# Two small reads of the first adjacency tiles at the start of a fused graph kernel

## What was changed

Ahead of b1, ScalarE issues two transfers. Each reads 64 bytes of every eighth row of one of the first two adjacency tiles (16 rows each) into a scratch buffer that nothing reads. SyncE waits for both at the end of the kernel, before its wait for the stores.

```diff
 ACT_ORDER = [
-    "b1, table 0, bias, norm 0 0, ...
+    "touch 0, touch 1, b1, table 0, bias, norm 0 0, ...
...
+        touched = sb("touched", [P // 4, 16], F32)
...
+        touch_in = sem("touch_in")
...
+            sp.wait_ge(touch_in, 32)
             sp.wait_ge(out_stored, 16 * (NC + 1))
...
+            def touch(m):
+
+                act.dma_start(touched[m * P // 8:(m + 1) * P // 8, :], adjT[0, m][0:P:8, 0:16]).then_inc(touch_in, 16)
```

More of the change, by code:

```diff
@@ L874, in _ @@
             run(ACT_ORDER, {
-                "b1": load_b1, "table": table,                 "norm": norm_apply, "relu3": input_relu,
+                "b1": load_b1, "touch": touch, "table": table,                 "norm": norm_apply, "relu3": input_relu,
                 "adj": adjacency_hi, "x2": x2_hi_part, "gather": agg_hi, "square": square,
```

## The computation

```python
h = maximum(_layernorm(x), 0.0);  x = x + gin(h, adj)        # agg = eps*h + adj @ h; RMSNorm MLP
h = maximum(_layernorm(x), 0.0);  x = x + graph_conv(h, adj) # adj @ LN(h), W_rel, W_root, relu
h = maximum(_layernorm(x), 0.0);  x = x + (adj @ (h @ W) + bias)
h = maximum(_layernorm(x), 0.0);  x = x + gated(h, adj != 0) # 5 GRU steps
return x       # x is (8, 1024, 128), adj is (8, 1024, 1024), all float32
```

## The kernel as it stood

| | |
|---|---|
| median of 3 runs | 169.21 us (168.86 to 169.43) |
| profiled execution | 168.97 us |
| its span, slowest core | 167.2 us (cores 166.6 to 167.2) |
| TensorE busy | 158.2 us, 95% of the span |
| VectorE, ScalarE, GpSimd busy | 108.5, 80.9, 63.5 us |
| share of the chain that ended last | TensorE 76%, DMA 4% |
| moved by DMA | 11.50 MB |

### Its profile

The page is one execution under the profiler, slowest core; times in us unless marked ns, Lnnn a source line. Parts: engine busy times, 40 slices in busy tenths (PEclk is TensorE's granted clock), DMA queues, the critical chain, the costliest instruction groups (busy, mean ns, idle before and its releaser), DMA issues.

```text
span 167.2 us, 2354 instructions; the slowest of 8 cores (166.6 to 167.2 us)
## 1 busy us (share of the span) xinstructions
PE 158.2 (95%) x738; PEld 106.1 (63%) x738; DVE 108.5 (65%) x293; ACT 80.9 (48%) x155; POOL 63.5 (38%) x91
## 2 busy tenths in 40 slices
PE   6989999999999999999999999999999999999962
PEld 6845688796545556565557754875487558674950
DVE  6859386999994878558755743565257515842694
ACT  4567386986451363205045542673176217621860
POOL 1620316442360045934741652256025603560330
PEclk9999999999999999999999999999999999999996
DMA  5999995950000430000000000000000000000003
GB/s 156 246 312 316 322 338 189 276 193 0 4 0 0 116 137 0 2 0 4 0 0 0 0 0 4 0 0 0 0 0 0 6 0 2 0 0 4 0 0 125
DMA packets 5056, 11.50 MB, mean 69 GB/s; under 512 B 562, under 2 KB 1074, under 8 KB 5044
## 3 DMA queue, kind: packets, MB, share of 16 engines
q1 hardware_dynamic: 5040, 11.35, 21.9%
q10 hardware_dynamic: 4, 0.00, 0.0%
HBM read 10.83 MB, written 0.52 MB: 68 GB/s over the span
## 4 chain that ended last, share of the span: by engine, by line
PE 76%; DVE 6%; DMA 4%; ACT 4%; POOL 3%; issue 2%; SPq 1%; POOLq 0%; DVEq 0%; ACTq 0%
PE bank L611 21%; PE bank L486 16%; PE bank L425 7%; PE bank L421 7%; PE bank L422 7%; PE bank L429 5%; DMA adj_raw<-in_adjT 4%; PE bank L452 2%; POOL h_lo L1206 2%; DVE h L1087 1%; PE bank L534 1%; PE bank L591 1%; PE bank L531 1%; PE bank L530 1%; PE bank L443 1%
## 5 line engine op out<-in xcount | busy, mean ns | idle before, releaser
L1189 POOL TENSOR_TENSOR gru_work<-gru_work,h 128x512 f32<-128x512 f32 (+1 forms) x11 | 13.1, 1196 | 33.9 <-ACT gru_work L835 33.9
L1149 POOL TENSOR_TENSOR rstd<-vareps,neghalf 128x2 f32<-128x2 f32 x20 | 14.1, 713 | 24.4 <-DVE vareps L939 15.1
L611 PE MATMUL bank<-edges,gn_hi 128*128 128x512 fp8e4 x80 | 20.6, 380 | 0.2
L611 PE MATMUL bank<-edges,gn_lo 128*128 128x512 fp8e4 x80 | 20.5, 379 | 0.0
L1053 DVE SCALAR_TENSOR_TENSOR s_lo<-bank,s_hi 128x512 fp32r<-128x512 f32 x10 | 6.9, 692 | 17.7 <-ACT s_hi L814 17.7
L486 PE MATMUL bank<-adj_raw,cb 128*128 128x512 f32 x36 | 16.5, 594 | 0.0
L814 ACT ACTIVATE s_hi<-bank 128x512 fp32r<-128x512 f32 x10 | 6.0, 598 | 17.9 <-PE bank L611 17.9
L486 PE MATMUL bank<-adj_raw,h 128*128 128x512 f32 x32 | 14.6, 592 | 0.0
L421 PE MATMUL bank<-h_hi,w_hi 128*128 128x512 f32 (+1 forms) x35 | 14.5, 414 | 0.0
L611 PEld LDWEIGHTS bank<-edges,gn_lo 128*128 128x128 f16 x80 | 7.8, 98 | 9.4
L421 PE MATMUL bank<-s_hi,w_hi 128*128 128x512 f32 (+1 forms) x33 | 13.5, 411 | 0.0
(11 more groups left out here) (133 smaller groups left out, 358.1 us busy)
## 6 DMA issues: line engine op xcount, KB each, us to landing
adj_raw<-in_adjT SPq DMA_DIRECT2D x16, 256.0 KB, 8.4
rows<-in_adj SPq DMA_DIRECT2D x8, 512.0 KB, 9.2
gru_work<-in_weights SPq DMA_DIRECT2D x1, 704.0 KB, 7.9
gru_work<-in_weights SPq DMA_DIRECT2D x2, 256.0 KB, 9.7
x_and_cols<-in_x SPq DMA_DIRECT2D x1, 266.0 KB, 2.7
x_and_cols<-in_x SPq DMA_DIRECT2D x1, 256.0 KB, 3.1
rms_b<-in_rms SPq DMA_DIRECT2D x1, 256.0 KB, 8.9
out<-x_and_cols SPq DMA_DIRECT2D x1, 256.0 KB, 2.1
```

The lines of the kernel that those rows point to most:

```text
L611: last = pe.matmul(P_S[c][:, :], piece[:, m, :], edges[:, m, half(c)], start=(a == 0 and m == 0 and piece is gn_hi), stop=(a == 1 and m == ...
L1149: pool.tensor_tensor(rstd[j][:, ts], vareps[j][:, ts], neghalf[:, ts], ALU.pow).then_inc(rstd_done[j], 1)
L1189: pool.tensor_tensor(z_t[:, c, within(q)], z_t[:, c, within(q)], h[:, ending(c, q)], ALU.mult).then_inc(old_part_done, 1)
```

## Forecast, written ahead of the run

The prediction took the adjacency tile stream to set the first eleven microseconds, with TensorE nearly gapless after. 169.21 us less 0.7 us, with the later b1 hidden, gave 168.5 us, range 167.8 to 169.6 us (8 in 10).

## On the chip

The edit cost 1.0% of the run time.

The changed kernel took 171.08 us (median of 6 runs, 169.59 to 171.52), the kernel before 168.99 us in 6 runs beside it (168.59 to 169.43). The ratio is 1.0104 with a 95% interval of [1.0079, 1.0129]: slower by about one per cent, above the stated range. The profiled execution is the fastest of the six: 169.59 us, with a span of 167.7 us, against 168.97 us and 167.2 us before. In some executions, of the kernel before as well (3 of 15 in a later set), two or more cores end some 5 us later or more at a granted clock of 0.949 or lower; the ratios leave these out, and where one of them is all there is, no ratio stands.

A forecast was written before the change was run, and what follows sets the result against it.

The forecast's parts named there:

- b1, the table load and the bias copy move later by 0.73 us, and that this is hidden: Kernel start: two extra issues move the bias copy from 3.63 to 4.36 us, hidden since the first tile frees its reader at 7.14 us.
- the dip in the stream at 4 to 6 us: Adjacency stream after x: 174 and 143 GB/s against 328, about 1.03 us lost to first-touch waits, 0.7 us of it recoverable.
- what comes off this stretch reaches the end nearly whole: First eleven microseconds: TensorE works almost without a gap after the gather at 10.58 us, so time saved before it nearly all counts.
- The named way to the slower side: Small packets ahead of x delay it about 0.73 us, norm and gathers shift, dip stays: 169.9 us; slower by over 0.3%: 0.14.

## Looking back

### Why the prediction was wrong

The main cause of the slowdown is b1, two transfers of 2 KB each, which the two small reads put ahead of them (the touches) push back by 0.9 us. b1 then falls among the adjacency tiles, and the copy on ScalarE that waits for it (the bias copy) starts at 6.59 us on the median core instead of 3.68 us. With b1 issued first and both touches kept behind it the kernel was back at the time before (ratio 1.0006, interval 0.9986 to 1.0026); with no touches and only b1 held to 1.47 us it showed the same loss (ratio 1.0110, interval 1.0032 to 1.0189, against 1.0104). About half of the loss is the late start of TensorE's work itself; the other half went away when TensorE had more to do ahead of it, and is put down to a fall of its clock.

- **The forecast that b1, the table load and the bias copy move later by 0.73 us, and that this is hidden.** This step failed. The later issue was right in size (0.91 us). But the forecast moved the landing by as much as the issue, as if a transfer took the same time wherever it is issued. It put the bias copy at 4.36 us; it stood at 5.18 to 6.88 us. It also took the slack from the first tile's reader at 7.14 us, which does not read the bias. What does are VectorE's step at 5.18 us and TensorE's bias products at 6.65 us. From these rows of the slowest core before, an estimate of the slack is 1.7 us: 0.9 us from the end of the copy to VectorE's step, and 0.8 us from the end of that step to the products. A shift of 0.73 us would have been hidden; one of 2.9 us (the medians, 6.59 for 3.68 us) was not. On the slowest core TensorE waited 1.52 us ahead of the bias products and reached its first gather at 9.15 us instead of 7.72 us (the median core at 8.86 us instead of 7.38 us).
- **What made the landing late.** With b1 issued at 1.47 us and the adjacency tiles held until it had landed, the copy started at 4.42 us on the median core, the shift of the issue and no more. With the tiles let go it started at 5.67 us. The Trainium skill, "DMA: Bandwidth & Descriptors", section "Issuing engines are not separate DMA queues", says that transfers begun by different engines run on the same 16 DMA engines and interleave. These two numbers agree with it: b1 has nothing ahead of it in ScalarE's queue and still comes later with SyncE's tiles beside it. The remaining 0.9 us between this kernel and the changed one (6.59 us) was not taken apart. There b1 also has the two touches ahead of it and is issued 0.17 us later; but the cores of either kernel lie 1.7 us and more apart, and the means of the eight differ by only 0.1 us (6.06 and 6.16 us).
- **The reading that the dip in the stream at 4 to 6 us is a wait for the first touch of the adjacency tensor, of which the touches take 0.7 us over.** This failed too. The mean rate of the eight cores in those two microseconds was 164 GB/s before, 182 GB/s with the touches ahead and 172 GB/s with the touches behind b1; at the 301 GB/s of the next microsecond, the 36 KB that 18 GB/s more carry in 2 us are worth 0.12 us. Even that may be chance: with the same touches and 15 warming products the rate was 167 GB/s. The dip moves with the start of the stream (it stood at 8 to 9 us when the tiles were held), so it belongs to the stream's start, but reading 64 bytes of every eighth row of two tiles doesn't remove it. Nor were the touches some microseconds ahead, as forecast: they landed 2.5 to 3.4 us (by core) after their issues at 0.73 and 1.16 us, so from about 3.4 us on and hardly ahead of the dip. What a much earlier read would do was not tested. The reading rested on a rate alone; nothing in it spoke of first touches.
- **The forecast that what comes off this stretch reaches the end nearly whole.** Nothing came off. The other direction, what is added to it, came through in part. On the slowest core the first gather began 1.43 us later, the first gather of 512 columns 0.45 us later (11.75 for 11.30 us), and the span grew by 0.5 us, because the late gathers found their tiles already there and didn't wait for them, where the kernel before had waited 0.74 us.
- **The clock, which the forecast left out.** It is about half of the median's loss. TensorE's wait of 1 to 2 us comes in the start, behind its warming products. With b1 late and no touches, three cores with the same start of the bias products ended at 169.7, 168.3 and 168.1 us: the first ran for some 3 us at a granted clock of 0.50. The kernel's time is that of the slowest of eight cores, so one such core is enough. A wait of this length doesn't always bring the fall: with the small reads taken from x one core waited 2.03 us and kept 1.00. Three more warming products in the changed kernel, with b1 as late as ever, brought it from 171.08 to 169.98 us, with no core over 168.7 us in six runs. The Trainium skill, "TensorE: Matmul & The Clock Gate", section "What's actually happening", says that the clock has two levels, 1.2 and 2.4 GHz, by how busy TensorE has been. The trace agrees on the levels, with 0.50 and 1.00 and nothing between that lasted. No trace of the changed kernel itself shows the fall, since the execution that was profiled is its fastest; for that kernel it is inferred from those warming products and from three cores of its other runs (169.5 to 169.7 us at mean clocks of 0.979 to 0.982). The other five cores at 169.0 us or more had 0.988 or 0.989, which may hold such a fall or not.
- **The named way to the slower side**, x landing late and the gathers with it for 169.9 us, wasn't what happened. VectorE's first look at x was 0.3 us later on the median core (4.09 for 3.77 us), but also at 4.00 us in the kernel that had no touches, and on the slowest core b1 ended the wait of every engine in turn. With the touches behind b1, x was not late (3.76 us).

### What to carry to other kernels

In this kernel a tiny transfer issued 0.9 us before a bulk stream landed in its own time; issued together with the stream's first tile, or 0.16 us ahead of it, it landed among the tiles, up to 3 us later for 0.9 us of issue. So the slack of such a transfer must be taken from where it would land among its neighbours, and whatever an in-order engine puts ahead of it counts. Where a wait on TensorE grows on several cores, look at the span and granted clock of every run's slowest core, and not at one fast profile: a loss of 0.6 us in the trace was 2.1 us in the median.

### What the runs showed of the hardware that was not expected

- Idle waits of similar length end differently. Ahead of the bias products, waits of 1.87, 1.90, 2.42 and 3.14 us were followed by a clock of 0.50; waits of 1.81, 1.87 and 2.03 us on other cores were not. With the wait of 3.14 us the lower clock was granted in all of 8 to 14 us, and that core's span was 171.0 us.
- A mean granted clock over a whole core doesn't tell where it was low. At 0.989 one core had lost it only in its last microseconds, with TensorE mostly idle, and ended at 167.0 us; another, with the two small reads taken from x, had it at 0.50 in all of 8 to 11 us, among its gathers, and ended at 168.8 us.
- The landing of a small transfer behind a stream varies much from core to core of one execution: the bias copy started between 4.98 and 7.17 us from the same issue at 1.47 us, and between 3.13 and 3.86 us when b1 was issued at 0.72 us.
- Two reads of 1 KB from x, which is being loaded at that moment, cost more ahead of b1 than two from the adjacency tiles, whose load begins only later (ratio 1.0189, interval 1.0133 to 1.0244, against 1.0104, interval 1.0079 to 1.0129). Why is open.
